# A Mamba block with a routed gate on one core: the six convolution units of the next sequence laid over all four chunks instead of three

## The chip, the cores and the metric

One core of one Trainium2 chip runs the whole kernel. The metric is the device time of one execution in microseconds. The kernel was timed three times, and one further execution was profiled.

## The reference, cut to what matters

16 sequences of 512 tokens with 256 features go through a Mamba block (input projection, causal convolution of four taps, a state-space scan, output projection) and are multiplied by a gate from one of eight experts. The part that matters here:

```python
zxbcdt = xn @ in_proj_w.T
z   = zxbcdt[..., :512]                   # gate, four blocks of 128 channels
xBC = zxbcdt[..., 512:512 + 768]          # x, B and C: six blocks of 128 channels
xBC = silu(causal_conv(xBC, conv_w, taps=4) + conv_b)
...                                       # dt, decay, states: chunks of 128 tokens, carried from chunk to chunk
y = (Y_diag + Y_off) + D * xs
y = y * silu(z)
y = y * rsqrt(mean(y ** 2) + eps) * rms_w
s = x + y @ out_proj_w.T
```

## The kernel before, in words

A first pass (normalisation, routing, scan coefficients) and the experts' gate fill the first quarter of the time. What follows is the main part: `main(s, b, ...)` runs once for each of the 16 sequences, with four chunks `c` of 128 tokens in it. `b` is the half of the double buffers that the sequence uses. Every engine has its own `main`; the order of instructions on each engine is the order in the text, and engines wait for each other through counted semaphores.

While the scan of sequence `s` runs, the projection and the convolution of sequence `s + 1` are done between its steps. This work comes in six **units** `u`, one for each block of 128 channels of x (0 to 3), B (4) and C (5). A unit is:

- `x_in` on TensorE (L1253): six matmuls into `bank[u % 2]`. It waits until the unit two before it has been convolved, as that used the same bank. For unit 0 it also waits for the transposed input `xT` of its sequence, which SyncE loads (L356).
- `tap_zero` on ScalarE (L634): reads the bank, scales it by the last tap, adds the bias, writes `xc`.
- `conv` on VectorE (L986): three further taps, each reading the bank shifted by 1, 2 or 3 tokens and adding to `xc`. Each tap waits for the one before it.

After units 0 to 3, and again after 4 and 5, `head_tokens` (VectorE, L992) corrects the first three tokens; then ScalarE applies silu to the whole of x (`silu_x`, L645) and of B and C (`silu_BC`, L649) at the end of chunk 2. The gate `z` has four units, one in each chunk: `z_in` on TensorE (L1258, into `bank[5]`), `z_out` on ScalarE (L640), and `silu_z` (L654) for three of them at the end of chunk 3.

Before the change, VectorE's `main` does two units in each of chunks 0, 1 and 2 and none in chunk 3: unit `2c` with its three taps put between other steps, and unit `2c + 1` in one piece ahead of `channel_sums` (L1089). TensorE projects unit `2c + 1` ahead of `z_in` in chunks 0 to 2, unit `2c + 2` behind `z_in` in chunks 0 and 1, and unit 0 of sequence `s + 2` behind `z_in` in chunk 3. `tap_zero` follows in the same places on ScalarE.

The other steps that the prediction names, on VectorE unless said otherwise: `over_rms` (L1098) scales the output projection of the chunk two back into `fo`; the output projection itself (`out_proj`, TensorE, L1393) of chunk `c - 1` runs in chunk `c`, and it needs the `fo` of the chunk before that, since both use a part of `bank[3]`. `y` of chunk 0 is made at L1125 and waits for `silu_z` (semaphore `sz_ready`); the state `S` (L1136, L1139) releases `z_in`. The matmuls of L1414 (`yd`) make the diagonal part of `y`, and their start is used below to cut a sequence into chunks. Transposes of x (TensorE, L1332) feed `xsT` (ScalarE, L706) and `Xdt` (VectorE, L1047). ScalarE squares `y` at L755 and normalises the input at L770.

Of the kernel before, what the change touches and what calls it, by code (L numbers as in the profile page):

```python
# [7 lines left out]
SEQS, SEQ, DM = 16, 512, 256  # L8
TOK = SEQS * SEQ
NCH = TOK // P  # L10
CPS = SEQ // P
# [3 lines left out]
ZT = DI // P  # L15
XT = (DI + 2 * NST) // P
# [16 lines left out]
def program(nc, x, norm_w, norm_b, in_proj_w, conv_w, conv_b, dt_bias, A_log, D, rms_w, out_proj_w,  # L33
# [16 lines left out]
    with ctx:  # L50
# [526 lines left out]
        def _(act):  # L577
# [53 lines left out]
            def tap_zero(s, b, u):  # L631

                act.wait_ge(x_unit, 6 * s + u + 1)
                act.activation(xc[:, b, u, :], bank[u % 2][:, :], ACT.Identity, bias=cbx[:, u:u + 1],  # L634
                               scale=cws[:, u, TAPS - 1:TAPS]).then_inc(tap0, 1)
# [68 lines left out]
            def x_by_token(n, c):  # L704
                act.wait_ge(xsT_done, n + 1)
                act.activation(xsT[:, c % 2, :], bank[2][:, :], ACT.Copy).then_inc(xsT_evac, 1)  # L706
# [28 lines left out]
            exponential(0, 0)  # L735
            seed(0, 0, 0, 0)
            tap_zero(1, 1, 0)

            def main(s, b, first, more, more2):
                for c in range(CPS):  # L740
                    n = 4 * s + c
                    nb_, nc_, ns_ = (b, c + 1, s) if c < CPS - 1 else (1 - b, 0, s + 1)
                    conv_now = more
                    if c < CPS - 1 or more:
                        x_by_token(n + 1, (c + 1) % CPS)
                    if c < CPS - 1:
                        exponential(n + 1, c + 1)
                    if c < CPS - 1 or more:
                        seed(n + 1, nb_, nc_, ns_)
                    if c == CPS - 2 and more:  # L750
                        exponential(n + 2, 0)
                    act.wait_ge(gated, n + 1)
                    if not (first and c == 0):
                        act.wait_ge(half_ready, n)
                    act.activation(ysq[:, :], y[:, c, :, :].rearrange("p k t -> p (k t)"), ACT.Square, scale=float(DI ** -0.5)).then_inc(sq_done, 1)  # L755
                    if conv_now and c < CPS - 1:
                        tap_zero(s + 1, 1 - b, 2 * c + 1)
                    if not first_chunk(first, c):
                        mean_square(n - 1, (c - 1) % CPS)
                    if conv_now:  # L760
                        z_out(s + 1, 1 - b, c, bank[5][:, :], ACT.Silu if c == CPS - 1 else ACT.Identity)
                    if conv_now and c < 2:
                        tap_zero(s + 1, 1 - b, 2 * c + 2)
                    if c == CPS - 1 and more2:
                        tap_zero(s + 2, b, 0)
                    if not first:
                        act.wait_ge(fo_ready, n - 3)
                    if c == 0:
                        act.wait_ge(xin_loaded[b], 8 * (s - b) + 16)
                    act.activation(xn[:, c, :], xin[:, b, c, :], ACT.Identity, bias=st_of(norm_st, n, 1), scale=st_of(norm_st, n, 0)).then_inc(xn_done, 1)  # L770
                    if c == CPS - 2 and conv_now:
                        silu_x(s + 1, 1 - b)
                        silu_BC(s + 1, 1 - b)
                    if c == CPS - 1 and conv_now:
                        silu_z(s + 1, 1 - b)
# [12 lines left out]
        def _(dve):  # L788
# [190 lines left out]
            def conv(s, b, u, taps):  # L979

                for tap in taps:
                    if tap == 1:
                        dve.wait_ge(tap0, 6 * s + u + 1)
                    else:
                        dve.wait_ge(conv_step, 3 * (6 * s + u) + tap - 1)
                    nc.vector.scalar_tensor_tensor(xc[:, b, u, tap:], bank[u % 2][:, 0:SEQ - tap], cws[:, u, TAPS - 1 - tap:TAPS - tap],  # L986
                                                   xc[:, b, u, tap:], ALU.mult, ALU.add).then_inc(conv_step, 1)

            def head_tokens(s, b, lo, hi):

                dve.wait_ge(conv_step, 3 * (6 * s + hi))
                nc.vector.tensor_tensor(xc[:, b, lo:hi, 0:TAPS - 1], xc[:, b, lo:hi, 0:TAPS - 1], head_fix[:, lo:hi, :], ALU.subtract).then_inc(corrected, 1)  # L992
# [104 lines left out]
                    dve.wait_ge(ob_ready, n - 1)  # L1097
                nc.vector.scalar_tensor_tensor(fo[:, c % 2, :], bank[3][:, 2 * P:], rstd[:, c:c + 1], xn[:, c, :], ALU.mult, ALU.add).then_inc(fo_ready, 1)  # L1098

            def main(s, b, first, more):  # L1100
                for c in range(CPS):
                    n = 4 * s + c
                    tok = slice(c * P, (c + 1) * P)
                    conv_now = more and c < 3
                    k4 = lambda a: a.rearrange("p (k t) -> p k t", t=P)

                    if not (first and c < 2):
                        over_rms(n - 2, (c - 2) % CPS)
                    if c == 1:
                        dve.wait_ge(ea_loaded[b], 16 * (s - b) + 32)  # L1110
                    if c > 0:
                        dve.wait_ge(yoff_done, 3 * s + c)
                        nc.vector.tensor_tensor(yo[:, :, :], k4(bank[5][:, :]), eab[:, b, :, tok], ALU.mult).then_inc(yo_ready, 1)
                    if conv_now:
                        conv(s + 1, 1 - b, 2 * c, (1,))
                    dve.wait_ge(yd_done, n + 1)
                    if c > 0:
                        dve.wait_ge(yo_ready, 3 * s + c)
                        nc.vector.tensor_tensor(y[:, c, :, :], k4(bank[4][:, :]), yo[:, :, :], ALU.add).then_inc(y_raw, 1)  # L1119
                    else:  # L1120

                        dve.wait_ge(sz_ready, s + 1)
                        if not first:
                            dve.wait_ge(gated, n)
                        nc.vector.tensor_tensor(y[:, c, :, :], k4(bank[4][:, :]), sz[:, b, :, tok], ALU.mult).then_inc(gated, 1)  # L1125
                    if conv_now:
                        conv(s + 1, 1 - b, 2 * c, (2,))
                    if c < CPS - 1 or more:
                        x_times_dt(n + 1, (c + 1) % CPS)
                    if conv_now:  # L1130
                        conv(s + 1, 1 - b, 2 * c, (3,))
                    if c < CPS - 1:

                        dve.wait_ge(snew_done, 3 * s + c + 1)
                        if c == 0:
                            nc.vector.tensor_copy(S[:, :], bank[5][:, :]).then_inc(S_ready, 1)  # L1136
                        else:
                            dve.wait_ge(Sd_ready, 2 * s + c)
                            nc.vector.tensor_tensor(S[:, :], bank[5][:, :], Sd[:, :], ALU.add).then_inc(S_ready, 1)  # L1139
                    if c < CPS - 1 or more:  # L1140
                        masked(n + 1, (c + 1) % CPS)
                        B_by_token(n + 1)
                    if conv_now:
                        conv(s + 1, 1 - b, 2 * c + 1, (1, 2, 3))
                        if c == 1:
                            head_tokens(s + 1, 1 - b, 0, ZT)
                        if c == 2:
                            head_tokens(s + 1, 1 - b, ZT, XT)
                    channel_sums(n, c)

            main(0, 0, True, True)
            with dve.Fori(0, SEQS // 2 - 1) as p:
                main(2 * p + 1, 1, False, True)
                main(2 * p + 2, 0, False, True)
            main(SEQS - 1, 1, False, False)
            over_rms(NCH - 2, CPS - 2)
            over_rms(NCH - 1, CPS - 1)

# [2 lines left out]
        def _(pe):  # L1161
# [214 lines left out]

            mm(bank[4][:, :], ident[:, :], wo[:, 0:2, :].rearrange("p k d -> p (k d)"), start=True, stop=True).then_inc(bank4_open, 1)
            x_in(1, 1, 0, False)

            def square_sums(n, c):  # L1380

# [14 lines left out]
            def main(s, b, first, more, more2):  # L1396
                for c in range(CPS):
                    n = 4 * s + c
                    tok = slice(c * P, (c + 1) * P)
                    conv_now = more  # L1400
# [33 lines left out]
                        CB(n + 1, bb, cc, ss, False)  # L1434
                    if c == CPS - 2 and more:
                        decay(n + 2, 1 - b, 0, s + 1, False)
                    if conv_now and c < CPS - 1:
                        x_in(s + 1, 1 - b, 2 * c + 1, False)
                    if conv_now:
                        if c < CPS - 1:  # L1440
                            pe.wait_ge(S_ready, 3 * s + c + 1)
# [7 lines left out]
                            pe.wait_ge(exp_done, n + 2)  # L1449
                        square_sums(n - 1, (c - 1) % CPS)  # L1450
                    if conv_now and c < 2:
                        x_in(s + 1, 1 - b, 2 * c + 2, False)
                    if c == CPS - 1 and more2:
                        x_in(s + 2, b, 0, False)
                    if c < CPS - 1 and not first_chunk(first, c):
                        pe.wait_ge(B_evac, n + 2)
                        out_proj(n - 1, (c - 1) % CPS)
# [12 lines left out]
def first_chunk(first, c):  # L1470
    return first and c == 0
# [33 lines left out]
```

## Time and profile before

| what | value |
|---|---|
| three timed runs | 861.59, 863.55, 863.60 us (median 863.55) |
| the profiled execution's own time | 865.63 us |
| its span, first to last instruction | 863.5 us |
| TensorE busy, mean granted clock | 730.5 us (85%), 0.975 |
| VectorE busy | 671.9 us (78%) |
| ScalarE busy | 593.3 us (69%) |
| GpSimd busy | 448.8 us (52%) |

Read it so: the span lies within the profiled execution's own time, with 2.1 us around it. Busy shares are means over the whole span, with stages of different kinds in it; the main part begins at about 256 us. In the rows below an operation has the line of the kernel that issued it, its start in us from the start of the span, its length, and in square brackets how long its engine had stood idle before it and what ended that.

### The profile page before, as it was taken

The numbers are of one execution on the slowest core, as the hardware profiler recorded it, in microseconds if no ns is written. First come the engines' busy times: TensorE is split into PE (matmuls) and PEld (weight loads), VectorE is DVE, ScalarE is ACT, GpSimd is POOL, SyncE is SP. The second block draws the span as 40 slices with busy tenths as digits, with TensorE's granted clock in tenths as the row PEclk, the third lists the DMA queues.
The fourth block names the chain that finished last, engine by engine and source line by source line (L and its number), as shares of the span: only waits on it lengthen the run. The fifth ranks groups of instructions, "written<-read, shape, count | busy, mean of one in ns | idle before, by whom it ended". The sixth has DMA issues, their size and how long they took to land.

```text
span 863.5 us, 16981 instructions
## 1 busy us (share of the span) xinstructions
PE 730.5 (85%) x5002; PEld 518.1 (60%) x5002; DVE 671.9 (78%) x1291; ACT 593.3 (69%) x1130; POOL 448.8 (52%) x543
## 2 busy tenths in 40 slices
PE   4575465478989999999999999999999999999983
PEld 3574432466866666656666666666666666665663
DVE  4999887532439798898979889897988889798862
ACT  5686733444666968778696877869687786878751
POOL 6386777310013645556464555645455564546553
PEclk9999997698999999999999999999999999999998
DMA  6876472586673040515224051432405132250410
GB/s 184 312 263 209 175 247 102 164 258 200 213 214 78 26 123 28 138 40 121 63 86 125 25 137 43 118 67 82 127 23 137 46 115 75 74 132 19 114 36 25
DMA packets 76811, 102.88 MB, mean 119 GB/s; under 512 B 10553, under 2 KB 60033, under 8 KB 76769
## 3 DMA queue, kind: packets, MB, share of 16 engines
q1 hardware_dynamic: 68593, 82.72, 33.3%
q0 software_dynamic: 7072, 18.83, 7.0%
q10 hardware_dynamic: 1104, 0.79, 0.3%
q8 instruction: 24, 0.39, 0.2%
q14 instruction: 18, 0.15, 0.1%
HBM read 64.94 MB, written 37.36 MB: 118 GB/s over the span
## 4 chain that ended last, share of the span: by engine, by line
PE 46%; DVE 17%; ACT 12%; issue 11%; POOL 7%; DMA 4%; SPq 2%; DVEq 0%; ACTq 0%; POOLq 0%
PE bank L1393 10%; PE bank L1258 7%; PE bank L1253 7%; DVE xc L986 7%; POOL sorted_scratch L452 5%; PE bank L1414 4%; PE bank L1407 3%; PE bank L1332 3%; ACT Em L702 3%; DMA ffn_x<-sorted_scratch 2%; PE bank L1321 2%; ACT sz L654 2%; PE bankL L1321 2%; ACT xsT L706 2%; ACT bank L720 2%
## 5 line engine op out<-in xcount | busy, mean ns | idle before, releaser
L986 DVE SCALAR_TENSOR_TENSOR xc<-bank,conv_w_scaled,xc 128x511 f32<-128x511 f32 (+2 forms) x288 | 213.9, 743 | 26.6 <-ACT xc L634 23.0
L544 POOL TENSOR_TENSOR y<-y,sz 128x512 f32<-128x512 f32 x48 | 61.2, 1275 | 173.5 <-DVE y L1119 173.5
L1253 PE MATMUL bank<-xT,w_in 128*128 128x512 f16 x576 | 142.5, 384 | 5.6 <-DVE xc L986 3.1
L1393 PE MATMUL bank<-w_out,y 128*128 128x256 f32 x512 | 124.8, 387 | 7.3 <-DVE BT L1042 3.9
L706 ACT ACTIVATE xsT<-bank 128x512 f32<-128x512 f32 x64 | 38.0, 594 | 112.4 <-PE bank L1332 112.4
L1393 PEld LDWEIGHTS bank<-w_out,y 128*128 128x128 f32 x512 | 95.0, 191 | 25.2 <-issue 6.8
L1258 PE MATMUL bank<-xT,w_in 128*128 128x512 f16 x372 | 90.7, 380 | 22.9 <-DVE S L1136 21.0
L1253 PEld LDWEIGHTS bank<-xT,w_in 128*128 128x128 f16 x576 | 57.0, 105 | 59.3 <-issue 8.0
L634 ACT ACTIVATE xc<-bank,conv_bias_all,conv_w_scaled 128x512 f32<-128x512 f32 x96 | 74.2, 774 | 22.0 <-PE bank L1253 21.2
L1037 DVE SCALAR_TENSOR_TENSOR Em<-Em,bank 128x1024 f32<-128x1024 f32 x64 | 77.4, 1210 | 5.9 <-ACT Em L702 5.9
L720 ACT ACTIVATE bank<-xc,D_by_channel 128x128 f32<-128x128 f32 x256 | 79.2, 366 | 0.0
L519 POOL DMA_INDIRECT gin<-gate_scratch,gidx x64 | 63.6, 994 | 27.3 <-issue 15.2
L1023 DVE TENSOR_TENSOR ffn_xT<-bank,ffn_xT 128x256 f16<-128x256 f32 x72 | 30.5, 424 | 59.3 <-ACT ffn_xT L677 59.2
L1258 PEld LDWEIGHTS bank<-xT,w_in 128*128 128x128 f16 x372 | 34.0, 98 | 70.8 <-DVE S L1136 27.8
L452 POOL DMA_INDIRECT sorted_scratch<-xn_all,pos_all x64 | 66.2, 1034 | 18.6 <-issue 18.0
L500 POOL TENSOR_TENSOR Xw<-xsT,w_all 128x512 f32<-128x512 f32 x48 | 50.1, 1044 | 47.3 <-ACT xsT L706 47.3
L1414 PE MATMUL bank<-Em,Xdt 128*64 128x128 f32 x1024 | 70.8, 281 | 3.1 <-DVE Xdt L1047 2.2
L1089 DVE TENSOR_REDUCE ysq_sums<-ysq 128x128 f32<-128x512 f32 x64 | 67.1, 1048 | 2.3 <-ACT ysq L755 2.3
L1047 DVE TENSOR_TENSOR Xdt<-bank,dt_all 128x512 f32<-128x512 f32 x64 | 43.8, 684 | 30.3 <-ACT xsT L706 30.3
L702 ACT ACTIVATE Em<-bankL 128x1024 f32<-128x1024 f32 x64 | 65.2, 1019 | 0.4 <-PE bankL L1346 0.2
L1231 PE MATMUL bank<-ident,x1g 128*128 128x128 f32 x128 | 31.6, 427 | 38.8 <-DVE x1g L927 38.4
L1414 PEld LDWEIGHTS bank<-Em,Xdt 128*64 128x64 f32 x1024 | 55.2, 137 | 15.4 <-issue 6.9
(233 smaller groups left out, 1622.9 us busy)
## 6 DMA issues: line engine op xcount, KB each, us to landing
ea_by_channel<-ea_scratch SPq DMA_DIRECT2D x30, 512.0 KB, 8.3
ffn_x<-sorted_scratch SPq DMA_DIRECT2D x72, 128.0 KB, 2.7
gate_scratch<-ffn_gate SPq DMA_DIRECT2D x36, 256.0 KB, 2.9
xT_scratch<-xTs SPq DMA_DIRECT2D x16, 512.0 KB, 3.4
xT<-xT_scratch SPq DMA_DIRECT2D x16, 512.0 KB, 9.9
out<-ob SPq DMA_DIRECT2D x16, 512.0 KB, 10.7
xg<-in_L_attn_x SPq DMA_DIRECT2D x15, 512.0 KB, 4.8
xin<-in_L_attn_x SPq DMA_DIRECT2D x15, 512.0 KB, 3.5
```

The costliest lines, as they stand in the source:

```text
L452: pool.indirect_dma_start(out=sorted_d, out_offset=bass.IndirectOffsetOnAxis(ap=pos_all[:, n:n + 1], axis=0), in_=xn_all[:, n, :], in_offs ...
L519: pool.indirect_dma_start(out=gin[:, b, c, :], out_offset=None, in_=gate_d, in_offset=bass.IndirectOffsetOnAxis(ap=gidx[:, b, c:c + 1], ax ...
L634: act.activation(xc[:, b, u, :], bank[u % 2][:, :], ACT.Identity, bias=cbx[:, u:u + 1], scale=cws[:, u, TAPS - 1:TAPS]).then_inc(tap0, 1)
L702: act.activation(Em[:, c % 2, :, :].rearrange("p h (f l) -> p f h l", f=2), bankL[:, :].rearrange("p (f h l) -> p f h l", f=2, h=H), ACT.E ...
L720: last = act.activation(bank[4][:, k * P:(k + 1) * P], xc[:, b, k, c * P:(c + 1) * P], ACT.Copy, scale=D_ch[:, k:k + 1])
L986: nc.vector.scalar_tensor_tensor(xc[:, b, u, tap:], bank[u % 2][:, 0:SEQ - tap], cws[:, u, TAPS - 1 - tap:TAPS - tap], xc[:, b, u, tap:], ...
L1037: nc.vector.scalar_tensor_tensor(Em[:, c % 2, :, :], Em[:, c % 2, :, :], 1.0, bank[3][:, 0:P].unsqueeze(1).to_broadcast([P, H, P]), ALU.mi ...
L1089: nc.vector.tensor_reduce(ysh[:, c % 2, :], ysq[:, :].rearrange("p (k t) -> p t k", t=P), AX.X, ALU.add).then_inc(half_ready, 1)
L1253: last = mm(bank[u % 2][:, :], wz[:, w, k, DI + u * P:DI + (u + 1) * P], xT[:, b, a, k, :], start=(i == 0), stop=(i == 3 * KT - 1))
L1258: last = mm(o, wz[:, w, k, m * P:(m + 1) * P], xT[:, b, a, k, :], start=(i == 0), stop=(i == 3 * KT - 1))
L1393: last = mm(bank[3][:, 2 * P:], y[:, c, k, :], wo[:, k, :], start=(k == 0), stop=(k == ZT - 1))
L1414: last = mm(bank[4][64 * (h % 2):64 * (h % 2) + 64, (h // 2) * P:(h // 2 + 1) * P], Xdt[:, c % 2, h * HD:(h + 1) * HD], Em[:, c % 2, h, :] ...
```

## The change

The units move by one place. Unit 0 of sequence `s + 2` is now convolved in chunk 3 of sequence `s`, in one piece ahead of `channel_sums`; chunk 0 then holds units 1 and 2, chunk 1 units 3 and 4, and chunk 2 unit 5 alone. TensorE and ScalarE follow: nothing of a unit in chunk 2, and in chunk 3 units 0 and 1 of sequence `s + 2`, unit 0 ahead of `z_in` and unit 1 behind it. Ahead of the first `main`, unit 0 of sequence 1 is convolved and unit 1 of sequence 1 is projected. `head_tokens` comes ahead of the one-piece unit. The last two sequences project nothing further, so VectorE's loop runs over six pairs instead of seven, with two more copies of `main` behind it.

```diff
 # ScalarE
             tap_zero(1, 1, 0)
+            tap_zero(1, 1, 1)
...
-                    if conv_now and c < CPS - 1:
-                        tap_zero(s + 1, 1 - b, 2 * c + 1)
+                    if conv_now and c < 2:
+                        tap_zero(s + 1, 1 - b, 2 * c + 2)
+                    if c == CPS - 1 and more2:
+                        tap_zero(s + 2, b, 0)
...
                     if conv_now and c < 2:
-                        tap_zero(s + 1, 1 - b, 2 * c + 2)
+                        tap_zero(s + 1, 1 - b, 2 * c + 3)
                     if c == CPS - 1 and more2:
-                        tap_zero(s + 2, b, 0)
+                        tap_zero(s + 2, b, 1)
 # VectorE
-                        conv(s + 1, 1 - b, 2 * c, (1,))        # and so for taps 2 and 3
+                        conv(s + 1, 1 - b, 2 * c + 1, (1,))
...
-                    if conv_now:
-                        conv(s + 1, 1 - b, 2 * c + 1, (1, 2, 3))
-                        if c == 1:
-                            head_tokens(s + 1, 1 - b, 0, ZT)
-                        if c == 2:
-                            head_tokens(s + 1, 1 - b, ZT, XT)
+                    if conv_now and c == 1:
+                        head_tokens(s + 1, 1 - b, 0, ZT)
+                    if conv_now and c == 2:
+                        head_tokens(s + 1, 1 - b, ZT, XT)
+                    if conv_now and c < 2:
+                        conv(s + 1, 1 - b, 2 * c + 2, (1, 2, 3))
+                    if c == CPS - 1 and more2:
+                        conv(s + 2, b, 0, (1, 2, 3))
                     channel_sums(n, c)
 
-            main(0, 0, True, True)
-            with dve.Fori(0, SEQS // 2 - 1) as p:
...
+            conv(1, 1, 0, (1, 2, 3))
+            main(0, 0, True, True, True)
+            with dve.Fori(0, SEQS // 2 - 2) as p:
+                main(2 * p + 1, 1, False, True, True)
+                main(2 * p + 2, 0, False, True, True)
+            main(SEQS - 3, 1, False, True, True)
+            main(SEQS - 2, 0, False, True, False)
+            main(SEQS - 1, 1, False, False, False)
 # TensorE
             x_in(1, 1, 0, False)
+            x_in(1, 1, 1, False)
...
-                    if conv_now and c < CPS - 1:
-                        x_in(s + 1, 1 - b, 2 * c + 1, False)
+                    if conv_now and c < 2:
+                        x_in(s + 1, 1 - b, 2 * c + 2, False)
+                    if c == CPS - 1 and more2:
+                        x_in(s + 2, b, 0, False)
...                                             # z_in, square_sums
                     if conv_now and c < 2:
-                        x_in(s + 1, 1 - b, 2 * c + 2, False)
+                        x_in(s + 1, 1 - b, 2 * c + 3, False)
                     if c == CPS - 1 and more2:
-                        x_in(s + 2, b, 0, False)
+                        x_in(s + 2, b, 1, False)
```

## Rows read from the trace of the kernel before

**Rows 1.** Windows of one sequence's chunks 0 to 3: busy us of each engine, clock.
```profile
330.48:342.03 11.55, 10.05 (x65) 6.70 (x64) 9.88 (x15) 9.84 (x17) 6.24 (x8) 1.00 0.09 25
342.03:352.16 10.13, 10.04 (x64) 6.70 (x63) 9.61 (x16) 5.96 (x12) 5.21 (x6) 1.00 0.24 73
352.16:361.42 9.26, 9.26 (x61) 6.34 (x60) 8.41 (x14) 7.38 (x13) 4.18 (x6) 1.00 0.93 206
361.42:368.11 6.69, 6.47 (x46) 4.49 (x45) 4.65 (x8) 5.80 (x11) 5.18 (x7) 1.00 0.17 50
```

**Rows 2.** Timeline of TensorE in chunks 2 and 3 of that sequence.
```profile
355.89 1.46 PE L1253 MATMUL bank<-xT,w_in 128*128 128x512 f16 x6
357.19 1.46 PE L1258 MATMUL bank<-xT,w_in 128*128 128x512 f16 x6
358.48 0.28 PE L1385 MATMUL bankL<-one_col,ysq_sums 128*128 128x1 f32 x2
...
362.73 1.97 PE L1393 MATMUL bank<-w_out,y 128*128 128x256 f32 x8 [0.22 <-DVE fo L1098]
...
365.30 1.46 PE L1258 MATMUL bank<-xT,w_in 128*128 128x512 f16 x6
...
366.74 1.46 PE L1253 MATMUL bank<-xT,w_in 128*128 128x512 f16 x6
```

**Rows 3.** Timeline of VectorE in the same stretch, to the next chunk 0.
```profile
356.04 0.68 DVE L1139 TENSOR_TENSOR S<-bank,Sd 128x512 f32<-128x512 f32 x1
...
358.69 2.31 DVE L986 SCALAR_TENSOR_TENSOR xc<-bank,conv_w_scaled,xc 128x511 f32<-128x511 f32 x3 [0.64 <-ACT xc L634]
...
362.11 0.47 DVE L1098 SCALAR_TENSOR_TENSOR fo<-bank,rstd,xn 128x256 f32<-128x256 f32 x1
...
365.91 0.69 DVE L1047 TENSOR_TENSOR Xdt<-bank,dt_all 128x512 f32<-128x512 f32 x1 [1.93 <-ACT xsT L706]
...
367.65 0.28 DVE L1042 COPY BT<-bank 128x128 f32<-128x128 f32 x1
367.85 1.05 DVE L1089 TENSOR_REDUCE ysq_sums<-ysq 128x128 f32<-128x512 f32 x1
368.82 0.47 DVE L1098 SCALAR_TENSOR_TENSOR fo<-bank,rstd,xn 128x256 f32<-128x256 f32 x1
369.21 0.74 DVE L986 SCALAR_TENSOR_TENSOR xc<-bank,conv_w_scaled,xc 128x511 f32<-128x511 f32 x1
370.96 0.69 DVE L1125 TENSOR_TENSOR y<-bank,sz 128x512 f32<-128x512 f32 x1 [1.01 <-issue]
```

**Rows 4.** Timeline of ScalarE in the same stretch.
```profile
357.35 0.63 ACT L755 ACTIVATE ysq<-y 128x512 f32<-128x512 f32 x1
357.87 0.78 ACT L634 ACTIVATE xc<-bank,conv_bias_all,conv_w_scaled 128x512 f32<-128x512 f32 x1
...
366.83 0.62 ACT L755 ACTIVATE ysq<-y 128x512 f32<-128x512 f32 x1
...
368.23 0.78 ACT L634 ACTIVATE xc<-bank,conv_bias_all,conv_w_scaled 128x512 f32<-128x512 f32 x1
...
369.40 1.47 ACT L654 ACTIVATE sz<-sz 128x1536 f32<-128x1536 f32 x1
```

**Rows 5.** Timeline, sequence 14, whose chunk 3 has no unit, to the next chunk 0.
```profile
814.30 1.97 PE L1393 MATMUL bank<-w_out,y 128*128 128x256 f32 x8 [0.22 <-DVE fo L1098]
...
821.70 0.69 DVE L1125 TENSOR_TENSOR y<-bank,sz 128x512 f32<-128x512 f32 x1 [0.83 <-issue]
```

**Rows 6.** Timeline, SyncE's load for unit 0, and the tile's times to landing.
```profile
351.32 0.39 SPq L356 DMA_DIRECT2D xT<-xT_scratch  x1
...
DMA to landing us min/median/max: 9.8/9.9/10.1
```

**Rows 7.** Timeline, chunk 0 of sequence 0.
```profile
261.41 0.68 DVE L1136 COPY S<-bank 128x512 f32<-128x512 f32 x1
...
262.64 1.46 PE L1258 MATMUL bank<-xT,w_in 128*128 128x512 f16 x6
```

More of the change, by code:

```diff
@@ L1098, in over_rms, with main @@
                 nc.vector.scalar_tensor_tensor(fo[:, c % 2, :], bank[3][:, 2 * P:], rstd[:, c:c + 1], xn[:, c, :], ALU.mult, ALU.add).then_inc(fo_ready, 1)
-            def main(s, b, first, more):
+            def main(s, b, first, more, more2):
                 for c in range(CPS):
@@ L1126, in main @@
                     if conv_now:
-                        conv(s + 1, 1 - b, 2 * c, (2,))
+                        conv(s + 1, 1 - b, 2 * c + 1, (2,))
                     if c < CPS - 1 or more:
@@ L1130, in main @@
                     if conv_now:
-                        conv(s + 1, 1 - b, 2 * c, (3,))
+                        conv(s + 1, 1 - b, 2 * c + 1, (3,))
                     if c < CPS - 1:
@@ L1142, in main @@
                         B_by_token(n + 1)
-                    if conv_now:
-                        conv(s + 1, 1 - b, 2 * c + 1, (1, 2, 3))
-                        if c == 1:
-                            head_tokens(s + 1, 1 - b, 0, ZT)
-                        if c == 2:
-                            head_tokens(s + 1, 1 - b, ZT, XT)
-                    channel_sums(n, c)
-            main(0, 0, True, True)
-            with dve.Fori(0, SEQS // 2 - 1) as p:
-                main(2 * p + 1, 1, False, True)
-                main(2 * p + 2, 0, False, True)
-            main(SEQS - 1, 1, False, False)
+                    if conv_now and c == 1:
[6 more added lines that the diff above has]
+                        conv(s + 2, b, 0, (1, 2, 3))
+                    channel_sums(n, c)
+            conv(1, 1, 0, (1, 2, 3))
[6 more added lines that the diff above has]
+            main(SEQS - 1, 1, False, False, False)
             over_rms(NCH - 2, CPS - 2)
```

## The prediction, made blind

> **What bounds the kernel now.** I read the granted clock and span first, then the timeline of several sequences, then busy time by chunk, then the chain of waits, and last the single rows of chunks 2 and 3, where the change acts. The main part is periodic: the output projection that opens chunk 3 stands at 362.73 us in one sequence and at 814.30 us in sequence 14 [rows 2, 5], and (814.30 - 362.73) / 37.63 is 12.0, so one sequence takes 37.63 us, and 362.73 belongs to sequence 2. That is also the sum of the four chunks, 11.55 + 10.13 + 9.26 + 6.69 [rows 1]. The clock stands at 1.00 in all four, so it plays no part here.
>
> Within a sequence the bound changes hands. Chunk 2 is full on TensorE: 9.26 us busy of 9.26 [rows 1]. Chunk 3 is full on nobody: TensorE 6.47 of 6.69, ScalarE 5.80, VectorE 4.65 [rows 1]. What sets its length is one chain over three engines. The output projection of chunk 2 starts at 362.73; behind it in TensorE's order come transposes, `z_in` at 365.30 and unit 0 at 366.74 [rows 2]; ScalarE can then do `tap_zero` at 368.23 and `silu_z` at 369.40 [rows 4]; and VectorE's `y` of the next chunk 0 stands at 370.96, 0.09 behind the end of `silu_z` (369.40 + 1.47), after an idle 1.01 [rows 3]. `y` is what the next sequence hangs on: the state `S` follows it in VectorE's order, and TensorE's next `z_in` waits for `S`. So I count a sequence in two pieces: from one `y` of chunk 0 to the output projection at the head of chunk 3, and from there to the next `y`, now 370.96 - 362.73 = 8.23 us.
>
> **What stays.** No unit is added or dropped: 96 projections, zero taps and triples of taps as before. Chunks 0 and 1 hold two units each on all three engines, in the same places as before and only with other numbers. A unit's projection waits for the unit two before it, which is as far ahead as before. So I give them no change. The order of `head_tokens` and the one-piece unit in chunk 1 is swapped, with the same sum.
>
> **Chunk 2, what is taken out.** TensorE loses a projection: `z_in` now starts at 357.19, 1.30 after unit 5's at 355.89 [rows 2]. But `z_in` also needs `S`, which ends at 356.04 + 0.68 = 356.72 [rows 3]; allowing 0.05 for the handoff it can't start before 356.77. Gain 357.19 - 356.77 = 0.42, not 1.30. The column sums and the output projection behind it move along.
>
> VectorE loses three taps, 2.31 us with 0.64 of waiting before them [rows 3]. They lie on the chain: they push `fo` at 362.11, and `fo` releases the output projection of chunk 3. But that one waited only 0.22 [rows 2]; without the taps `fo` waits for TensorE's own projection of the chunk before and comes well ahead, so what is won is 0.22 and then TensorE's order binds. ScalarE's zero tap (0.78) [rows 4] goes too, beside this. Gain of chunk 2: 0.42 + 0.22 = 0.64. Bounds: nothing, if another wait takes over, and 1.30 + 0.22 = 1.52, if `S` held nobody up. I take 0.64, as the row of `S` stands where it is whatever is behind it.
>
> **Chunk 3, what is put in.** I measure from the output projection, both paths to `y`.
>
> *TensorE and ScalarE.* Unit 0 now stands ahead of `z_in`, and unit 1 has unit 0's old place. So `z_in` and all behind it come one projection later, 366.74 - 365.30 less the column sums' 0.14, that is 1.30 to 1.33. ScalarE's new zero tap (0.78) falls into the time in which it now waits for TensorE and costs nothing itself. The second zero tap, and `silu_z` behind it, come 1.33 later, so this path lengthens by 1.33. A check from sequence 14, whose chunk 3 has no unit at all: there `y` comes 821.70 - 814.30 = 7.40 after the output projection [rows 5], against 8.23 with one unit. So chunk 3 has no room for even its first unit: that one costs 0.83 there.
>
> *VectorE.* Now `channel_sums` starts at 367.85, 5.12 after the output projection [rows 3]. The new taps take that place, but need `tap_zero` of unit 0: the square starts at 366.83, 4.10 after the output projection; in chunk 2 a zero tap follows a square by 0.52 and lasts 0.78 [rows 4]; so it ends at 4.10 + 0.52 + 0.78 = 5.40, and the taps start at about 5.43, 0.31 later than `channel_sums` does now. Three taps take 2.31 [rows 3]; back to back an operation starts 0.08 ahead of the shown end of the one before (367.65 + 0.28 against 367.85, 368.82 + 0.47 against 369.21 [rows 3]), so 2.23. All behind it (`channel_sums`, `fo`, the first tap of unit 1) moves by 0.31 + 2.23 = 2.54. `y` had 1.01 of idle time ahead of it [rows 3], with the same 0.08 that is 1.09 of room. So this path lengthens by 2.54 - 1.09 = 1.45.
>
> The later one decides: 1.45, with `silu_z` 0.12 behind. Bounds: 1.33, if VectorE's room is a little larger, and 2.54, if none of it can be used. I take 1.45, since that room is in a row.
>
> Two waits that the move could have run into. The load of `xT` for unit 0 is issued at 351.32 and lands 9.9 later [rows 6], at 361.2; unit 0 now wants it at about 364.7, 2.57 (365.30 - 362.73 [rows 2]) behind an output projection at 362.09. It had 5.5 us of room and has 3.4: nothing, as long as landing stays below 13.3. And `silu_x`, `silu_BC` at the end of chunk 2 get their inputs earlier, but they follow ScalarE's order, so nothing is won there.
>
> **The ends.** In sequence 0 the three taps of unit 0 now come ahead of chunk 0 and push `S`; it ends at 261.41 + 0.68 = 262.09, and `z_in` stands at 262.64 behind a projection [rows 7], so 0.55 of room. By the same handing-on `S` comes 0.6 later: 0.06 is left. Bounds: 0 and 2.31. In sequence 14 chunk 2 wins its 0.64 and chunk 3 gets nothing. The two more copies of VectorE's `main` replace loop turns, and I take nothing for them.
>
> **The sum.** For sequences 0 to 13: 1.45 - 0.64 = +0.81 each, 14 x 0.81 = +11.34. Sequence 14: -0.64. Head: +0.06. Together +10.76 us. On the profiled execution's 865.63 that is 876.4; that execution lies 2.1 above the median of the timed runs, 863.55, on which it is 874.3. The busy sums hardly move; a sequence goes from 37.63 to 38.44.
>
> **The rivals.**
>
> *Evening out pays.* VectorE's busy time by chunk is 9.88, 9.61, 8.41, 4.65 [rows 1]: one triple of taps from the third to the fourth makes it more even, and VectorE is idle 1.93 and 1.01 in chunk 3 [rows 3], together more than the 2.31. If the added unit fitted into that, only the gain of chunk 2 would be left: 15 x -0.64 = -9.6, 854 us. It decides at `y`: the change wins as long as `y` comes less than 8.23 + 0.64 = 8.87 after the output projection. Against it: the 1.93 lies ahead of `Xdt`, where the zero tap isn't ready yet, so only the 1.01 can be used, and TensorE's part of the path has no idle time at all. Sequence 14 [rows 5] speaks against it most. The Trainium skill, Perfetto Trace Analysis, section Optimization Strategy, advises this move: where the most contended engine changes over time, "performance may be improved by interleaving those regimes". By that rule the time would be this rival's; the rows agree that the bound changes hands, but not that chunk 3 has room. 0.10.
>
> *Both cancel.* If `S` did not hold `z_in`, chunk 2 would win 1.52, and chunk 3 costs 1.45: 14 x -0.07 - 1.52 = -2.5, 861 us, within what a measurement tells. Against it: `S` ends behind a chain of VectorE's operations that the change doesn't touch. 0.08.
>
> *The gain doesn't arrive.* If the output projection at the head of chunk 3 found a new wait (the `fo` of the chunk before, or the copy of B that frees the bank), the 1.45 would stand alone: 14 x 1.45 = +20.3, 884 us. For it: TensorE's order is so full there that a few tenths of handoff eat the 0.64. Against it: the output projection of chunk 1 would start at 358.48 - 0.42 + 0.14 = 358.20 and last 1.97 as its like does [rows 2], and `fo` would end 0.5 later at 360.7, some 1.4 ahead of 362.09. 0.12.
>
> **How the numbers follow.** The forecast has 0.70, with its own range from 14 x (1.33 - 0.64) - 0.6 = +9 to about +15, or 872 to 879. A measurement of this kernel tells about 0.3%, 2.6 us, from no change. Faster 0.10, the same 0.08, slower 0.70 + 0.12 = 0.82. The range starts where slower starts, 866, and reaches to the third rival, 884; left out are the first two, 0.18.
>
> **What would show it.** Right: a sequence of about 38.4 us; chunk 2 at about 8.8 and the output projection following `yd` without a wait; `z_in` in chunk 2 right behind `S`; `y` of chunk 0 about 9.7 after the output projection, with little or no idle time of VectorE before it. Wrong: `y` at 8.9 or less after it (then it is faster), the taps of unit 0 waiting long for their zero tap, an idle TensorE ahead of unit 0 for `xT`, or chunks 0 and 1 of another length than 11.55 and 10.13.

## The result, and the profile after

The changed kernel takes 875.75 us (median of four runs, 871.21 to 879.20) against 863.58 for the kernel before: a ratio of 1.0135, 95% interval 1.0079 to 1.0191, slower. The forecast was 874.3. The profiled execution takes 874.76 us, its span 873.0.

First the length of a sequence, cut into chunks as in [rows 1]. Windows of sequence 6 of the changed kernel, chunks 0 to 3:

```profile
484.79:496.46 11.67, 10.04 (x64) 6.70 (x64) 11.04 (x17) 9.81 (x16) 5.86 (x7) 1.00 0.08 22
496.46:506.59 10.13, 10.04 (x64) 6.70 (x63) 9.46 (x15) 5.96 (x12) 5.20 (x6) 1.00 0.25 71
506.59:515.45 8.86, 8.13 (x54) 5.67 (x53) 7.29 (x12) 6.70 (x12) 3.37 (x5) 1.00 0.98 214
515.45:523.20 7.75, 7.75 (x54) 5.08 (x53) 4.64 (x7) 6.65 (x12) 6.39 (x8) 1.00 0.14 44
```

The sum is 38.41 us, 0.78 more than 37.63. Chunk 2 lost 0.40, chunk 3 gained 1.06. Chunk 0 gained 0.12, though its work is the same: it is cut at `yd` of TensorE, and VectorE's `y` is now that much later behind it. Chunk 3 is now full on TensorE (7.75 of 7.75), chunk 2 no longer (8.13 of 8.86).

TensorE in chunks 2 and 3 of that sequence, the answer to [rows 2]:

```profile
509.88 0.61 PE L1354 MATMUL bankL<-csr,csl 128*128 128x512 bf16 x2
511.21 1.47 PE L1266 MATMUL bank<-xT,w_in 128*128 128x512 f16 x6 [0.73 <-DVE S L1142]
512.52 0.28 PE L1394 MATMUL bankL<-one_col,ysq_sums 128*128 128x1 f32 x2
512.66 1.97 PE L1402 MATMUL bank<-w_out,y 128*128 128x256 f32 x8
...
515.45 1.09 PE L1423 MATMUL bank<-Em,Xdt 128*64 128x128 f32 x16
516.48 1.99 PE L1402 MATMUL bank<-w_out,y 128*128 128x256 f32 x8
...
519.08 1.46 PE L1261 MATMUL bank<-xT,w_in 128*128 128x512 f16 x6
520.37 1.46 PE L1266 MATMUL bank<-xT,w_in 128*128 128x512 f16 x6
...
521.81 1.46 PE L1261 MATMUL bank<-xT,w_in 128*128 128x512 f16 x6
```

`z_in` of chunk 2 (511.21) has no projection ahead of it any more, and stands idle 0.73 until `S` is there. The output projection at 516.48 follows `yd` by 1.03 with no wait, where it had 0.22 [rows 2].

VectorE in the same stretch, the answer to [rows 3]:

```profile
510.47 0.68 DVE L1142 TENSOR_TENSOR S<-bank,Sd 128x512 f32<-128x512 f32 x1
...
514.67 0.48 DVE L1101 SCALAR_TENSOR_TENSOR fo<-bank,rstd,xn 128x256 f32<-128x256 f32 x1 [1.16 <-PE bank L1402]
...
519.69 0.69 DVE L1050 TENSOR_TENSOR Xdt<-bank,dt_all 128x512 f32<-128x512 f32 x1 [2.40 <-ACT xsT L706]
...
521.42 0.28 DVE L1045 COPY BT<-bank 128x128 f32<-128x128 f32 x1
521.92 2.32 DVE L989 SCALAR_TENSOR_TENSOR xc<-bank,conv_w_scaled,xc 128x511 f32<-128x511 f32 x3 [0.21 <-ACT xc L634]
524.16 1.05 DVE L1092 TENSOR_REDUCE ysq_sums<-ysq 128x128 f32<-128x512 f32 x1
525.12 0.47 DVE L1101 SCALAR_TENSOR_TENSOR fo<-bank,rstd,xn 128x256 f32<-128x256 f32 x1
525.52 0.74 DVE L989 SCALAR_TENSOR_TENSOR xc<-bank,conv_w_scaled,xc 128x511 f32<-128x511 f32 x1
526.17 0.68 DVE L1128 TENSOR_TENSOR y<-bank,sz 128x512 f32<-128x512 f32 x1
```

From `Xdt` to `y` VectorE no longer waits, but for 0.21 ahead of the three taps; the 1.01 ahead of `y` is gone, and the 1.93 ahead of `Xdt` grew to 2.40. And ScalarE, the answer to [rows 4]:

```profile
521.13 0.76 ACT L634 ACTIVATE xc<-bank,conv_bias_all,conv_w_scaled 128x512 f32<-128x512 f32 x1
...
523.30 0.78 ACT L634 ACTIVATE xc<-bank,conv_bias_all,conv_w_scaled 128x512 f32<-128x512 f32 x1 [0.48 <-PE bank L1261]
...
524.47 1.47 ACT L654 ACTIVATE sz<-sz 128x1536 f32<-128x1536 f32 x1
```

`silu_z` ends at 525.94, and `y` starts 0.23 later: it was released a little before VectorE came to it.

### The profile page after: what moved, and what is told of

It reads as the page before. It is cut to its first block, busy times and chain, and to the rows that moved or that the text cites. A ratio compares the mean times of both kernels' runs of the same rounds, so it can differ in the third digit from the quotient of the medians.

```text
span 873.0 us, 16911 instructions
## 1 busy us (share of the span) xinstructions
PE 732.3 (84%) x5002; PEld 515.9 (59%) x5002; DVE 670.8 (77%) x1291; ACT 595.5 (68%) x1130; POOL 448.6 (51%) x543
## 4 chain that ended last, share of the span: by engine, by line
PE 57%; DVE 16%; issue 9%; POOL 7%; ACT 5%; DMA 4%; SPq 1%; DVEq 0%; ACTq 0%; POOLq 0%
PE bank L1402 13%; PE bank L1266 9%; PE bank L1261 9%; POOL sorted_scratch L452 5%; PE bank L1423 5%; PE bank L1416 5%; DVE xc L989 4%; DMA ffn_x<-sorted_scratch 3%; PE bank L1441 3%; PE bank L1340 3%; DVE S L1142 2%; PE bank L1329 2%; PE bankL L1329 2%; ACT sz L654 2%; PE bank L1307 2%
```

## The experiments

The runs e1 to e4 were timed once each, and single times differ by more than what is asked of them: the last two matmuls of the head ahead of the convolution (TensorE, L1377 in the kernel before, L1385 in the changed one) end anywhere from 252.1 to 257.7 us in these executions. So all runs are read by the length of a sequence and its two pieces, from `y` of chunk 0 to the output projection of chunk 3 and from there to the next `y`. Both hold within 0.03 us from sequence 3 to 12.

| kernel | to the output projection | from there to `y` | a sequence |
|---|---|---|---|
| before | 29.40 | 8.23 | 37.63 |
| changed | 28.71 | 9.70 | 38.41 |
| e1, changed without unit 0 | 28.72 | 8.26 | 36.98 |
| e2, changed without its taps | 28.72 | 9.55 | 38.27 |
| e3, changed with its taps only | 28.71 | 9.39 | 38.10 |
| e4, changed, `silu_z` first | 28.72 | 9.68 | 38.40 |
| e5, changed, `S` ahead | 27.62 | 9.70 | 37.32 |
| e6, before, `S` ahead | 28.55 | 8.23 | 36.78 |
| e7, before, `silu_z` first | 30.41 | 6.85 | 37.26 |
| e8, before, both | 29.75 | 6.84 | 36.59 |

**e1: chunk 2's part alone.**

```diff
 # TensorE, chunk 3
-                        x_in(s + 2, b, 0, False)
+                        pe.wait_ge(xT_loaded[b], 8 * (s + 2 - b) + 16)
+                        pe.sem_inc(x_unit, 1)
 # ScalarE
-                        tap_zero(s + 2, b, 0)
+                        act.wait_ge(x_unit, 6 * (s + 2) + 1)
+                        act.sem_inc(tap0, 1)
 # VectorE
-                        conv(s + 2, b, 0, (1, 2, 3))
+                        dve.sem_inc(conv_step, 3)
```

Expected: 

> The changed kernel with unit 0 of the next sequence left out in chunk 3 (no projection, no zero tap, no taps; from sequence 2 on the first block of x is not convolved). So only the emptied chunk 2 is left of the change, and chunk 3 holds one unit, as before. A sequence takes 37.63 us before and 38.41 after. My theory: the chunk 2 part wins 0.64 to 0.70 and no more, the output projection to y of chunk 0 goes back to 8.2 us; a sequence of 36.95 us. If VectorE's three taps were what held chunk 2, it would win their 2.3 us: 35.3. If nothing is won there: 37.63.

Measured: a sequence of 36.98 us, 855.3 us in one run beside 863.88 for the kernel before. The gain is 0.65 a sequence and no more, and chunk 3 with one unit takes what it took before. The output projection and `y` in the timeline of this run:

```profile
508.22 1.99 PE L1403 MATMUL bank<-w_out,y 128*128 128x256 f32 x8
516.47 0.69 DVE L1129 TENSOR_TENSOR y<-bank,sz 128x512 f32<-128x512 f32 x1 [0.56 <-issue]
```

**e2: without VectorE's three taps of unit 0.** Their count is handed on at the next chunk 0.

```diff
-                        conv(s + 2, b, 0, (1, 2, 3))
...
+                    if conv_now and c == 0 and not first:
+                        dve.wait_ge(tap0, 6 * (s + 1) + 1)
+                        dve.sem_inc(conv_step, 3)
```

Expected: 

> The changed kernel with only VectorE's three taps of unit 0 left out (from sequence 2 on); its projection and its zero tap stay ahead of z_in in chunk 3. My theory: two paths of nearly the same length, so taking VectorE's away brings only the difference, y of chunk 0 at 9.56 us after the output projection instead of 9.70, a sequence of 38.27 us. If VectorE's taps alone are what costs: 36.95. If the projection alone costs and the taps are covered: 38.41, unchanged.

Measured: 38.27 (874.4 us in one run). The same two operations in its timeline:

```profile
516.16 1.99 PE L1403 MATMUL bank<-w_out,y 128*128 128x256 f32 x8
525.72 0.69 DVE L1131 TENSOR_TENSOR y<-bank,sz 128x512 f32<-128x512 f32 x1 [1.17 <-ACT sz L654]
```

VectorE now stands idle 1.17 and waits for `silu_z`: the other path is there, 0.14 behind.

**e3: the taps alone.** The first two edits of e1, with the taps kept.

Expected: 

> The changed kernel with the projection and the zero tap of unit 0 left out (from sequence 2 on), its three taps of VectorE kept (they read what the bank last held). My theory: VectorE's path stands alone; the taps need not wait 0.31 us for their zero tap any more, so y comes 9.37 to 9.4 us after the output projection and a sequence takes 38.1 us. If TensorE's and ScalarE's path alone costs: 36.95. If the two costs add up rather than run side by side, this and the run without taps would together give back the whole 1.47 us of chunk 3, each a part of it.

Measured: 38.10 (875.69 us in one run); `y` stands 9.38 after the output projection.

```profile
520.03 1.99 PE L1403 MATMUL bank<-w_out,y 128*128 128x256 f32 x8
529.41 0.68 DVE L1129 TENSOR_TENSOR y<-bank,sz 128x512 f32<-128x512 f32 x1
```

Each half of unit 0 alone costs nearly the whole: 1.32 without the taps, 1.16 with nothing but them, 1.47 together. They run side by side; they do not add. The 0.31 that e3 is below the changed kernel is the wait for the zero tap: its taps start 5.15 after the output projection (525.18 in its trace) instead of 5.44.

**e4: the gate first.** In the changed kernel `silu_z` moves ahead of the zero tap of unit 1.

```diff
+                    if c == CPS - 1 and conv_now:
+                        silu_z(s + 1, 1 - b)
                     if c == CPS - 1 and more2:
                         tap_zero(s + 2, b, 1)
...
-                    if c == CPS - 1 and conv_now:
-                        silu_z(s + 1, 1 - b)
```

Expected: 

> The changed kernel with silu_z ahead of the zero tap of unit 1 on ScalarE, so that y of chunk 0 gets its gate about 1.3 us earlier. My theory: VectorE's path sets y, so nothing moves: 38.41 us, at best 0.1 less. If ScalarE's path were what sets y: 37.6 us or less.

Measured: 38.40 (877.75 us in one run). `silu_z` now starts 6.23 after the output projection instead of 7.99, and `y` does not follow it:

```profile
480.59 2.00 PE L1402 MATMUL bank<-w_out,y 128*128 128x256 f32 x8
486.82 1.48 ACT L654 ACTIVATE sz<-sz 128x1536 f32<-128x1536 f32 x1
490.27 0.68 DVE L1128 TENSOR_TENSOR y<-bank,sz 128x512 f32<-128x512 f32 x1
```

The first tap of unit 1, which stands ahead of `y`, did not wait for its later zero tap either. So VectorE's path sets `y` in the changed kernel.

**e5 and e6: `S` ahead in VectorE's order**, in the changed kernel and in the kernel before. In chunk 0 it comes right behind `y`, in chunks 1 and 2 ahead of the third tap.

```diff
+                    if c == 0:
+                        dve.wait_ge(snew_done, 3 * s + c + 1)
+                        nc.vector.tensor_copy(S[:, :], bank[5][:, :]).then_inc(S_ready, 1)
                     if conv_now:
                         conv(s + 1, 1 - b, 2 * c + 1, (2,))     # 2 * c in the kernel before
                     if c < CPS - 1 or more:
                         x_times_dt(n + 1, (c + 1) % CPS)
+                    if 0 < c < CPS - 1:
+                        ...                                     # S of chunks 1 and 2
                     if conv_now:
                         conv(s + 1, 1 - b, 2 * c + 1, (3,))
-                    if c < CPS - 1:
-                        ...                                     # S of chunks 0 to 2
```

Expected of e5: 

> The changed kernel with VectorE's S one or two places ahead in its order: in chunk 0 right behind y, in chunks 1 and 2 ahead of the third tap. Nothing is left out. It tests the step that z_in of chunk 2 is held by S in the changed kernel. My theory: S comes 0.65 us earlier in chunks 1 and 2 and z_in follows it; chunk 2 wins up to 0.65 again, chunk 1 about 0.4 to 0.6; chunk 0 wins only about 0.2, as ScalarE and VectorE are full there. A sequence of about 37.1 to 37.4 us instead of 38.41, some 15 to 19 us less than the changed kernel, 857 to 860. If z_in is not held by S in chunk 2: no gain there, 37.8 us.

Expected of e6: 

> The kernel before with the same two moves of S. My theory: in chunk 2 unit 5's projection stands between the decay and z_in and covers S, so chunk 2 wins nothing; chunk 1 wins 0.4 to 0.6, chunk 0 about 0.2. A sequence of 36.8 to 37.0 us instead of 37.63, some 10 to 12 us less in all, 852 to 854: the fastest so far, and still ahead of the changed kernel with the same moves. If chunk 2 won as much as in the changed kernel, the two would keep their distance of 0.78 us a sequence or widen it.

Measured: e5 861.65 us against 865.63 for the kernel before in the same call, ratio 0.9955 (0.9929 to 0.9981), a sequence of 37.32. e6 takes 853.89 us, ratio 0.9869 (0.9826 to 0.9912), 36.78 a sequence. Cut at VectorE's `y` of each chunk, e6 wins 0.18 in chunk 0, 0.60 in chunk 1 and 0.07 in chunk 2, as expected. e5 wins 0.33, 0.64 and 0.10. Its sequence lies within the 37.1 to 37.4 that was expected, its time a little above the expected 857 to 860. The part that missed is chunk 2: it gave 0.10 where up to 0.65 was expected. The rows of e5's chunk 2 say why:

```profile
506.29 0.68 DVE L1139 TENSOR_TENSOR S<-bank,Sd 128x512 f32<-128x512 f32 x1
...
507.03 1.47 PE L1265 MATMUL bank<-xT,w_in 128*128 128x512 f16 x6
...
508.67 0.28 DVE L1045 COPY BT<-bank 128x128 f32<-128x128 f32 x1
...
509.01 1.99 PE L1401 MATMUL bank<-w_out,y 128*128 128x256 f32 x8 [0.21 <-DVE BT L1045]
```

`z_in` did follow `S`: it starts 0.67 behind the decay (506.36), where it stood 1.33 behind it (511.21 - 509.88). But the output projection then waits for the copy of B, which frees its bank and which no earlier `S` moves. In the changed kernel that wait was just covered: there the copy ends at 512.48 and the output projection starts at 512.66. The copy ahead of the masking was not run. Both read one bank, and the count that follows the copy tells TensorE that both are done; with the copy first, TensorE could write the bank while VectorE still reads it.

**e7 and e8: the gate first in the kernel before**, with the first tap of unit 0 behind `y` of chunk 0; e8 has the `S` of e6 too.

```diff
+                    if c == CPS - 1 and conv_now:
+                        silu_z(s + 1, 1 - b)
                     if c == CPS - 1 and more2:
                         tap_zero(s + 2, b, 0)
 # VectorE
-                    if conv_now:
+                    if conv_now and c > 0:
                         conv(s + 1, 1 - b, 2 * c, (1,))
...
-                        conv(s + 1, 1 - b, 2 * c, (2,))
+                        conv(s + 1, 1 - b, 2 * c, (2,) if c else (1, 2))
```

Expected of e7: 

> The kernel before with silu_z ahead of the zero tap of unit 0 on ScalarE, and the first tap of unit 0 behind y of chunk 0 on VectorE. Nothing is left out. It is the counterpart of the run that put silu_z first in the changed kernel and moved nothing there. My theory: in the kernel before ScalarE's path sets y of chunk 0, so here y comes about 7.0 us after the output projection instead of 8.23. What follows y on VectorE then waits for the zero tap and for xsT, so S comes only about 0.45 us earlier: a sequence of 37.2 us, some 6 to 7 us less in all. If ScalarE's path did not set y in the kernel before: 8.2 and 37.6 us.

Expected of e8: 

> The kernel before with silu_z first, the first tap behind y, and S ahead in VectorE's order as in the run on the kernel before. My theory: with S ahead ScalarE's order from the end of chunk 3 through chunk 0 is full, and moving silu_z inside it takes no work out of it, so little is added to the 36.78 us a sequence of the run with S alone: 36.5 to 36.8 us. If the two gains add: 36.3 or less, 846 to 848 us.

Measured: e7 861.07 us against 863.99, ratio 0.9966 (0.9949 to 0.9984), 37.26 a sequence; `y` comes 6.85 after the output projection, but `S` 10.2 after it, against 10.75, so most of the earlier `y` is lost again. The time fell by 2.9 where 6 to 7 was expected: sequences 1 to 13 give 13 x 0.37 = 4.8 in the traces, and sequence 14 is 0.53 longer (37.33 against 36.80). In the kernel before ScalarE's path did set `y`: with the gate ahead, `y` follows it at once and comes earlier, where in e4 it did not:

```profile
511.75 1.97 PE L1393 MATMUL bank<-w_out,y 128*128 128x256 f32 x8 [0.22 <-DVE fo L1098]
517.09 1.48 ACT L654 ACTIVATE sz<-sz 128x1536 f32<-128x1536 f32 x1
518.60 0.69 DVE L1125 TENSOR_TENSOR y<-bank,sz 128x512 f32<-128x512 f32 x1
```

e8 takes 852.29 us, ratio 0.9860 (0.9826 to 0.9893), 36.59 a sequence: 0.19 less than e6 by the trace, and not to be told from it by time. e6 and e8 are faster than both kernels.

## Why the prediction was right, and the step that missed

*The pieces.* Chunk 2 gave 0.64 by the prediction, 0.69 in the table. Of the 0.05 too little most is in the output projection: its row of before shows 0.22 of idle time, but it stood 1.31 behind `yd` and now stands 1.03 behind it, 0.28. The 0.42 of `z_in` came as 0.41, for the reason given, `S`: the row says so, and e5 shows `z_in` moving with `S`. Chunk 3 cost 1.45 by the prediction and 1.47 by the table, with VectorE's path the longer by 0.14 (0.12 predicted); e2, e3 and e4 show both paths and which one decides. The zero tap of unit 0 was ready 5.41 after the output projection (521.13 + 0.76 - 516.48), against 5.40, and unit 0 did not wait for `xT`, which is issued at 505.74 in this sequence and lands 10.0 later, 3.3 ahead of its use at 519.08.

*The sum* was +10.76. The trace has 13 sequences at 0.78 each, one of them 0.27 more (a correction of the first tokens, L995, that took 1.00 instead of 0.16; e3 and e4 show the same, e1, e2 and e5 do not; why is open), sequence 14 at 36.12 - 36.80 = -0.68, and the head with sequence 0 at +0.79: +10.5 from the end of the head on. The spans differ by 9.5, as the part ahead of the convolution was 1.0 shorter in this execution. The measured medians differ by 12.2, which the interval of the ratio covers.

*The step that failed* is the term for the head, +0.06, and it weighs little in the sum. The prediction let the three taps ahead of chunk 0 push `S` by 0.6 into 0.55 of room ahead of `z_in`, so that 0.06 was left. In the changed kernel `z_in` has no such room: it stands idle 1.39 for that `S`.

```profile
261.56 1.47 PE L1266 MATMUL bank<-xT,w_in 128*128 128x512 f16 x6 [1.39 <-DVE S L1139]
```

The 0.55 of [rows 7] was read where TensorE ran at a granted clock of 0.63 shortly before (last section), so that the projection ahead of `z_in` came late. Counted from the start of the head's last two matmuls (252.11 before, 251.10 changed), `S` came 0.42 later and `z_in` even 0.07 earlier, but that is luck of this one trace of the kernel before. e7 has the same head, at a clock of 1.00 and with one tap more between `y` and `S`; there `z_in` starts 9.66 after those matmuls (253.65):

```profile
263.31 1.47 PE L1258 MATMUL bank<-xT,w_in 128*128 128x512 f16 x6 [0.59 <-DVE S L1136]
```

In the changed kernel it is 10.46. So at the same clock the taps hold back the first `z_in` by at least 0.8, not 0.06. How much of that reaches the end of the kernel is open, as no trace has the unaltered kernel before with a clock of 1.00 there.

*The rivals.* Evening out does not pay here: e1, which is the changed kernel without the unit that was put into chunk 3, is 1.43 us a sequence faster than the changed one, so that unit finds no room. By 36.78 against 37.32 the uneven layout stays ahead with `S` moved in both. The Trainium skill's advice to interleave regimes (Perfetto Trace Analysis, Optimization Strategy) held here only in that the emptied chunk got shorter. That both cancel was priced with a gain of 1.52 if `S` held nobody up; e5 shows that it could not have come to that, as with an earlier `S` only 0.10 more is won in chunk 2 before the copy of B holds the output projection. That copy is one of the two waits that the third rival named; in the changed kernel it came 0.18 ahead of its use, and the gain arrived.

## What to carry to other kernels

Moving work from a full stage to a stage with idle engines pays only if the idle time lies where the work can start. In chunk 3 VectorE was idle 2.9 us, but 1.9 of it came before the work's input could exist, and the engines that feed the work were on the path. Before a step is moved, follow each of its parts on its own engine from the last common point to the next: what decides is the longest of those paths, and taking out one of two paths of nearly equal length gives little (0.14 in e2 and 0.31 in e3, against 1.43 for both in e1). And where a consumer waits, look first at what its producer does just before: putting `S` ahead of a tap that is needed only later won more (0.85 us a sequence in e6) than the emptied chunk did (0.69).

## What the runs showed of the hardware

A wait of TensorE alone does not say whether its granted clock falls. In sequence 0 of the kernel before, TensorE had waited 2.16 us ahead of its first `yd`; the granted clock over the next 4.6 us was 0.63, a mix of its two levels (2.4 and 1.2 GHz), and the 16 matmuls took 1.84 us:

```profile
256.59 1.84 PE L1414 MATMUL bank<-Em,Xdt 128*64 128x128 f32 x16 [2.16 <-DVE Xdt L1047]
```

```profile
256.60:261.20 4.60, 4.60 (x26) 3.36 (x27) 2.99 (x5) 1.44 (x2) 2.89 (x3) 0.63 0.97 142
```

e6, e7 and e8 have the same head and the same wait of 2.16 us, but their clock stayed at 1.00 over the next 4.6 us, and the same matmuls took 1.09. The rows of e7:

```profile
258.13 1.09 PE L1414 MATMUL bank<-Em,Xdt 128*64 128x128 f32 x16 [2.16 <-DVE Xdt L1047]
```

```profile
258.13:262.73 4.60, 4.59 (x33) 2.80 (x33) 3.43 (x6) 2.89 (x7) 2.89 (x3) 1.00 0.86 151
```

In the changed kernel a second projection filled part of that wait, 0.86 was left, and the clock stayed at 1.00 too:

```profile
255.57 1.09 PE L1423 MATMUL bank<-Em,Xdt 128*64 128x128 f32 x16 [0.86 <-DVE Xdt L1050]
```

```profile
255.57:259.00 3.43, 3.43 (x29) 2.50 (x30) 3.36 (x6) 1.90 (x3) 2.82 (x3) 1.00 0.94 183
```

So with the long wait the clock fell in one trace of four, and with the short one in none of the six (the changed kernel and e1 to e5). That the filled wait kept the clock up is not shown, and why the one execution differed is open. A row that is read behind such a dip, as [rows 7] was, has room in it that another execution need not have.
